# Spreading the sort's digits with TensorE, an iota in PSUM, two pairs of PSUM banks in the factor loop, and the attention's weights fetched at another place

## The chip, the cores and the metric

The kernel runs on one core of one Trainium2 chip. The metric is the time of one execution on the device, in microseconds (us). The engines are PE (TensorE), DVE (VectorE), ACT (ScalarE), POOL (GpSimd) and SP (SyncE, which here only issues DMAs). Each runs its own stream of instructions in order; they meet through semaphores only.

## The reference

The reference is a chain of four graph networks on 3125 nodes and 103125 directed edges (each edge in both directions and a loop at every node), with a residual and a layer norm after each:

```python
edge_index = jnp.stack([src, dst])
x = _layernorm(x + _L0_gnn_ref(x, edge_index, ...))                              # 4 message layers, summed by src
x = _layernorm(x + _L1_gnn_ref(x, edge_attr_64, edge_attr_9, ..., edge_index))   # attention over the edges of a node
x = _layernorm(x + _L2_gnn_ref(x, edge_index, edge_attr_16, ...))                # messages, summed by dst
x = _layernorm(x + _L3_gnn_ref(x, edge_index))                                   # degree-normalised sum
```

In the attention, `wk = mlp2(edge_features, k_w1, k_b1, k_w2, k_b2)` and `wv` likewise depend on the edge alone. The kernel computes both for all edges ahead of the layers; this text calls them the factors. Sums over the edges of a node need the edges ordered by node: the kernel sorts them itself, once by src (order "s") and once by dst (order "d").

## The kernel before

The edges lie as 128 partitions by 806 columns. A sort gives every edge a slot, and POOL scatters one record per edge into a DRAM table, one indirect DMA for each column: 806 for "s" (`scatter_s_pool`, L705) and then 806 for "d" (`scatter_d_pool`, L718). Both are in POOL's stream one after the other; the second also waits for the slots of "d" (`row_set`) and for groups of 62 columns of records (`fields_dve`, fed by `features_sp`).

While POOL scatters "s", the other engines sort "d". A node number is split into its low seven bits (`lo8`) and its block of 128 nodes (`hi8`). There are NT8 = 101 turns of W = 8 columns, twice:

- Totals (`totals_dve`, `totals_pe`): `digits_of` builds two one-hot tiles on DVE (L482 and L484, each comparing `node_iota` with a column), PE adds their products in bank 3.
- Places (`places_pe`, `places_act`, `places_dve`, `places_sp`): for every edge, how many earlier ones have its node. SP fetches rows of 8 x 128 low digits and node numbers from DRAM, the same row to all partitions (`lo_bc`, `node_bc`; L567, L571). DVE makes `oh_loT` from the first (L635), and compares the second with the columns in eight scalar_tensor_tensor instructions (`tied`, L642). PE's prefix (L595, L598) fills bank 4, ACT copies it (`snap`, L610), PE's gather (L587) multiplies `oh_loT` with it into bank 5, and DVE picks from that (`chosen`, `nrank`, `pos8`; L620 to L625). `oh_loT` has one buffer. Turn t works on column group t in stage 0 (`k.live(0)`), t-1 in stage 1 and t-2 in stage 2.

The rows that SP fetches are written to DRAM before the totals: PE turns `lo8` and `node8` (`rows_pe`), DVE copies them out of PSUM (`rows_dve`), SP stores them (`rows_sp`).

Then comes the factor loop (`factor_pe`, `factor_act`), 202 turns of 512 edges, which waits on ACT for `row_set`. Of a group PE makes the transpose (bank 0), the first product (bank 1) and the second product (banks 2 and 3); ACT copies the transpose out (`einT`, L871), applies the relu (`ehid`, L865), copies the second product out (`eo`, L854) and stores it. After the loop PE turns the keys of "s", the nodes are transposed, and the products of layer 0 are made (`node_products`, last transfer L1036). In layer 0, `scatters_end` then holds all engines until the last scatter of "d" has landed (`gone_d`); after it DVE clears `aggT` (L1270), SP fetches a chunk (L1327) and the message loop of layer 0 starts.

In the factor loop the orders within one turn are, on PE: second product of group t-5, first product of t-4, transpose of t-3; on ACT: copy-out and store of t-5, relu of t-4, copy of t-3. The second product's waits are

```python
pe.wait_ge(e_relu.sem, e_relu.n + i + 1)
if k.has(5, 1):
    pe.wait_ge(e_out.sem, e_out.n + i)
```

Between the fourth layer and the attention, all engines pass: the output product (`out_dve`, `out_pe`), `layernorm`, `transpose_nodes`, the turning and storing of the keys of "d" (`keys_pe`, `keys_dve`, `keys_sp`), the weights (`weights1_sp`: 19 transfers of Wq and the two C tensors, 4 small ones, 2 of `xn` to `xr2`, one word of `nodeT`), and a join, after which the q product starts (L1466).

Of the kernel before, what the change touches and what calls it, by code (L numbers as in the profile page):

```python
# [5 lines left out]
ALU = mybir.AluOpType  # L6
# [6 lines left out]
P = 128  # L13
# [4 lines left out]
W = 8  # L18
# [97 lines left out]
def build(nc, x_in, src_in, dst_in, ea16, ea64, ea9, L0_W_in, L0_b_in, L0_eW1, L0_eb1, L0_eW2, L0_eb2, L0_nW1,  # L116
# [3 lines left out]
    with ExitStack() as ctx:  # L120
# [53 lines left out]
        lorow = dram("lorow", [EC8 * P], BF16)  # L174
        noderow = dram("noderow", [EC8 * P])
# [112 lines left out]
        node_bc = [hT[:, j * W * P:(j + 1) * W * P] for j in range(2)]  # L288
# [6 lines left out]
        lot = ts("lot", [P, 7 * P], BF16)  # L295
        nodet = ts("nodet", [P, 7 * P])
        oh_lo = [ts(f"oh_lo{j}", [P, W, P], BF16) for j in range(2)]
        oh_hi = [ts(f"oh_hi{j}", [P, W, NB], BF16) for j in range(2)]
        lo_bc = [ts(f"lo_bc{j}", [P, W * P], BF16) for j in range(2)]
# [4 lines left out]
        earlier = ts("earlier", [P, P])  # L304
# [170 lines left out]
        turned_lo, gathered, rows_kept = sig("oht_set"), sig("local_done"), sig("keys_copied")  # L475
        rows_turned, rows_out = sig("keys_turned"), sig("keys_out")
        lo_in = [sig(f"keys_in{j}") for j in range(2)]
        node_in = [sig(f"feat_in{j}") for j in range(2)]

        def digits_of(k, s_):  # L480
            i, j = k.i(s_), k.buf(s_)
            dve.tensor_tensor(oh_hi[j][:], node_iota[:, 0:NB].unsqueeze(1).broadcast_to([P, W, NB]),  # L482
                              hi8[:, bass.ds(i * W, W)].unsqueeze(2).broadcast_to([P, W, NB]), ALU.is_equal)
            dve.tensor_tensor(oh_lo[j][:], node_iota[:].unsqueeze(1).broadcast_to([P, W, P]),  # L484
                              lo8[:, bass.ds(i * W, W)].unsqueeze(2).broadcast_to([P, W, P]), ALU.is_equal).then_inc(digits.sem, 1)

        def columns_dve():
# [3 lines left out]
            dve.memset(node8[:, EC:EC8], float(NPAD))  # L491
            dve.tensor_scalar(earlier[:], node_iota[:], lane[:, 0:1], None, ALU.is_lt)
# [5 lines left out]

        def rows_pe():

            pe.wait_ge(done.sem, done.n)
            pe.nop(nofuse=True)
            for lo, of in ((4, lo8), (6, node8)):
                for h in range(0, EC8, P):
                    w = min(P, EC8 - h)
                    ins = pe.transpose(PS[0:w, lo * 512 + h:lo * 512 + h + P], of[:, h:h + w], ident[:])
                rows_turned.at(ins)

        def rows_dve():
            dve.wait_ge(rows_turned.sem, rows_turned.n)  # L510
            w = EC8 // P * P
            for lo, to in ((4, lot), (6, nodet)):
                rows_kept.at(dve.tensor_copy(to[:, 0:w], PS[:, lo * 512:lo * 512 + w]))
                rows_kept.at(dve.tensor_copy(to[0:EC8 - w, w:w + P], PS[0:EC8 - w, lo * 512 + w:lo * 512 + w + P]))

        def rows_sp():
            sp.wait_ge(rows_kept.sem, rows_kept.n)
            sp.nop(nofuse=True)
            w = EC8 // P * P
            for to, from_ in ((lorow, lot), (noderow, nodet)):  # L520
                rows_out.at(sp.dma_start(to[0:w * P].rearrange("(h t p) -> t h p", t=P, p=P),
                                         from_[:, 0:w].rearrange("t (h p) -> t h p", p=P)), 16)
                rows_out.at(sp.dma_start(to[w * P:EC8 * P].rearrange("(t p) -> t p", p=P), from_[0:EC8 - w, w:w + P]), 16)
            sp.wait_ge(rows_out.sem, rows_out.n)
            sp.nop(nofuse=True)
# [34 lines left out]
        def places_sp():  # L560
            def turn(k):
                if k.live(0):
                    i, j = k.i(0), k.buf(0)
                    if k.has(0, 2):
# [1650 lines left out]
```

## Time and profile before

| | |
|---|---|
| median of 3 runs | 12728.05 us (12725.08 to 12728.57) |
| profiled execution, its own time | 12736.31 us |
| its span | 12734.5 us |
| PE, DVE, ACT, POOL busy | 73%, 46%, 11%, 65% of the span |
| granted TensorE clock, mean | 0.759 |

The page gives these shares for the whole span, but the change touches two stretches only: 0 to 2452 us, where the edges are sorted and scattered, and 7069 to 7140 us, the passage to the attention. In each the question is which engine's work ends last, so the timeline of the engines is read there, and the granted clock is read for each stretch.

### The profile page before, as it was taken

Reading aid. Unit: us, or ns where it says so; the run is one execution under the profiler, and the core shown is the slowest. Engines: PE = TensorE matmul, PEld = TensorE weight load, DVE = VectorE, ACT = ScalarE, POOL = GpSimd, SP = SyncE. Lnnn points to the kernel's source line nnn. Section 1 sums busy time; section 2 is a strip of 40 time slices with the busy share of each in tenths; the row PEclk is TensorE's granted clock in tenths of the full one; section 3 lists DMA queues with packets and bytes.
Section 4 is the critical chain, followed back from the end, with each engine's and each line's share of the span. In section 5 each row is a group of like instructions: output and inputs, shape, how many; then the busy total and the mean of one; then the engine's idle time right before and its main releaser. Section 6 shows DMA issues by size and latency. Waiting matters only on the chain. (4 is left out here: it accounts for less than half of the span.)

```text
span 12734.5 us, 184073 instructions
## 1 busy us (share of the span) xinstructions
PE 9280.1 (73%) x46241; PEld 7390.3 (58%) x46242; DVE 5831.8 (46%) x14092; ACT 1419.8 (11%) x2535; POOL 8296.8 (65%) x8276
## 2 busy tenths in 40 slices
PE   3777888277767777776777799999993557885333
PEld 1665444266656656665666577777773546774333
DVE  9772000144434444443444355555557764443333
ACT  0002333011111111111111000000000001110000
POOL 4777777777747757774777376777760007775776
PEclk6557898577777777777777799999996658886555
DMA  1343343122222222222222478788882212221111
GB/s 54 104 109 117 133 141 126 41 52 52 51 56 52 52 40 66 52 52 42 52 52 51 112 205 204 205 205 203 205 203 62 87 46 66 63 64 32 26 26 26
DMA packets 818891, 1141.33 MB, mean 90 GB/s; under 512 B 245286, under 2 KB 442294, under 8 KB 817332
## 3 DMA queue, kind: packets, MB, share of 16 engines
q1 hardware_dynamic: 368706, 611.18, 17.8%
q0 software_dynamic: 277888, 340.47, 12.5%
q10 hardware_dynamic: 172146, 187.95, 4.5%
q8 instruction: 60, 0.98, 0.0%
q14 instruction: 91, 0.75, 0.0%
HBM read 939.74 MB, written 199.09 MB: 89 GB/s over the span
## 5 line engine op out<-in xcount | busy, mean ns | idle before, releaser
L1085 POOL DMA_INDIRECT gx_l<-xr,gi_l x4160 | 3999.0, 961 | 2555.6 <-DVE gi_l L1169 1289.9
L1565 PE MATMUL psum<-cw,xa 128*128 128x256 f32 (+1 forms) x8320 | 2117.4, 397 | 0.0
L1565 PEld LDWEIGHTS psum<-cw,xa 128*128 128x128 f32 (+1 forms) x8320 | 1443.5, 189 | 612.2 <-issue 482.4
L1242 PE MATMUL psum<-ptab,oht 128*128 x6656 | 1170.4, 350 | 559.2 <-issue 434.6
L1191 DVE TENSOR_TENSOR aggT_l<-aggT_l,psum 64x128 f32 x4160 | 1158.0, 278 | 878.2 <-DVE aggT_l L1191 731.0
L1242 PEld LDWEIGHTS psum<-ptab,oht 128*128 128x128 f32 x6656 | 1111.6, 261 | 652.5 <-issue 651.5
L705 POOL DMA_INDIRECT slots_s<-rec_s,row_s x806 | 1017.4, 1262 | 400.0 <-issue 395.2
L1203 DVE TENSOR_TENSOR pre_s_l<-psum,gx_l 128x512 f32<-128x512 f32 x520 | 359.7, 692 | 1962.5 <-DMA gx_l<-xr,gi_l 1908.5
L1553 POOL DMA_INDIRECT wkv<-wtab,ei x832 | 905.1, 1088 | 461.1 <-issue 371.8
L1546 POOL DMA_INDIRECT gx<-xr,gi x832 | 787.8, 947 | 405.5 <-issue 252.6
L2123 POOL DMA_INDIRECT gx_l<-xr,gi_l x832 | 800.7, 962 | 332.5 <-issue 237.0
L718 POOL DMA_INDIRECT slots_d<-rows_d,row_d x806 | 785.5, 975 | 245.6 <-issue 245.6
L1097 PE MATMUL psum<-ident,pre_s_l 128*128 128x128 f32 x2080 | 380.4, 312 | 691.2 <-DVE pre_s_l L1203 690.0
L1125 PE MATMUL psum<-w,h_l 128*128 128x128 f32 x4160 | 832.9, 362 | 0.0
L1125 PEld LDWEIGHTS psum<-w,h_l 128*128 128x128 f32 x4160 | 707.6, 257 | 170.2 <-issue 170.2
L1097 PEld LDWEIGHTS psum<-ident,pre_s_l 128*128 128x128 f32 x2080 | 249.9, 156 | 801.2 <-issue 801.1
L1136 PE MATMUL psum<-oh,msg_l 128*64 128x128 f32 x4160 | 670.7, 330 | 0.0
L1632 DVE TENSOR_TENSOR xa<-oh,shb 128x512 f32<-128x512 f32 (+1 forms) x1040 | 661.3, 685 | 7.7 <-DMA shb<-shT 3.6
L1136 PE MATMUL psum<-oh_b_l,msg_l 128*64 128x128 f32 x4160 | 657.8, 325 | 0.8 <-DVE oh_b_l L1180 0.8
L1136 PEld LDWEIGHTS psum<-oh,msg_l 128*64 128x64 f32 x4160 | 601.7, 172 | 44.6 <-issue 28.7
L1136 PEld LDWEIGHTS psum<-oh_b_l,msg_l 128*64 128x64 f32 x4160 | 590.8, 169 | 44.1 <-issue 27.8
L1160 ACT ACTIVATE msg_l<-psum 128x512 f32<-128x512 f32 x520 | 310.6, 597 | 2595.0 <-PE psum L1125 2595.0
(340 smaller groups left out, 11752.0 us busy)
## 6 DMA issues: line engine op xcount, KB each, us to landing
shb<-shT SPq DMA_DIRECT2D x1872, 128.0 KB
kr<-keyrow_s SPq DMA_DIRECT2D x416, 256.0 KB
gx_l<-xr,gi_l POOLq DMA_INDIRECT x4992
wtab<-eo ACTq DMA_DIRECT2D x152, 512.0 KB, 3.1
vtab<-kv ACTq DMA_DIRECT2D x208, 256.0 KB, 2.4
v_in<-vtab SPq DMA_DIRECT2D x104, 512.0 KB, 3.5
hT<-noderow SPq DMA_DIRECT2D x101, 512.0 KB
kr<-keyrow_d SPq DMA_DIRECT2D x208, 128.0 KB
```

Of the source, the lines that this page charges most:

```text
L705: scattered[j].at(pool.indirect_dma_start(slots["s"], bass.IndirectOffsetOnAxis(ap=row["s"][:, c:c + 1], axis=0), rec_s[:, c, :], None, bo ...
L718: gone_d[j].at(pool.indirect_dma_start(slots["d"], bass.IndirectOffsetOnAxis(ap=row["d"][:, g * FC + c:g * FC + c + 1], axis=0), rows_d[:, ...
L1085: pool.indirect_dma_start(gx[j][:, c_, :], None, xr, bass.IndirectOffsetOnAxis(ap=gi[j][:, c_:c_ + 1], axis=0)).then_inc(rows_in[j].sem, 16)
L1125: ins = pe.matmul(bank[2][:, q * P:(q + 1) * P], h1[:, q * P:(q + 1) * P], w2[:], start=False, stop=True, skip_group_check=True)
L1136: ins = pe.matmul(sums(j, t // per), msg[j][:, t * D:(t + 1) * D], ohs[j][:, t, :], start=t % per == 0, stop=(t + 1) % per == 0)
L1191: ins = dve.tensor_tensor(a, a, sums(j, h), ALU.add)
L1242: ins = pe.matmul(bank[0][:, t * D:(t + 1) * D], oht[:, t * P:(t + 1) * P], ptab[:, bass.ds(bl[t // PER["s"]] * D, D)], start=True, stop=True)
L1546: pool.indirect_dma_start(gx2[j][:, t, :], None, xr2, bass.IndirectOffsetOnAxis(ap=gi1[j][:, t:t + 1], axis=0)).then_inc(rows_in1[j].sem, 16)
L1553: pool.indirect_dma_start(wkv[j][:, t, :], None, wtab, bass.IndirectOffsetOnAxis(ap=ei1[j][:, t:t + 1], axis=0)).then_inc(wrows_in[j].sem, 16)
L1565: ins = pe.matmul(bank[2 + p][:, t % 2 * OKV:(t % 2 + 1) * OKV], xa[j][0:n_, c, t * P:(t + 1) * P], cw[0:n_, c, :], start=c == 0, stop=c = ...
L1632: ins = dve.tensor_tensor(xa[j][0:n_, c, :], xT2[j][0:n_, :], shb[j][0:n_, c, :], ALU.mult)
L2123: pool.indirect_dma_start(gx[j][:, c_, :], None, xr, bass.IndirectOffsetOnAxis(ap=gi[j][:, c_:c_ + 1], axis=0)).then_inc(rows_in3[j].sem, 16)
```

## The change

1. Sort, places: the two rows no longer come from DRAM. `rows_pe`, `rows_dve`, `rows_sp` and `places_sp` are gone. `columns_dve` lays both digits out side by side in `dig16` (bf16, the block times 128) and makes small masks (`mine16`, `low16`, `ones16`). In each turn PE turns 16 columns of digits into 16 rows in bank 3 (`in_rows`), DVE multiplies them with `mine16` into `rows16` (16 partitions x 1024), and PE spreads them over the partitions with four products of 512 columns, into banks 6, 7 (`lo_bc`) and 0, 1 (`node_bc`).
2. Sort, digits: `digits_of` reads the iota from a copy in PSUM, bank 2.
3. Factor loop: the second product alternates between banks 2, 3 and 6, 7, and waits for the copy-out of the group two before.
4. Passage to the attention: the keys of "d" and the weights come ahead of the output product, 19 of the transfers are issued by ACT, and the two of `xn` go out between layer norm and transposes.

```diff
             dve.tensor_tensor(oh_hi[j][:], node_iota[:, 0:NB].unsqueeze(1).broadcast_to([P, W, NB]),
->           dve.tensor_tensor(oh_hi[j][:], iota_ps[:, 0:NB].unsqueeze(1).broadcast_to([P, W, NB]),
...
         def places_pe():
             pe.wait_ge(done.sem, done.n)
             def turn(k):
+                if k.live(0):
+                    i = k.i(0)
+                    if k.has(0, 1):
+                        pe.wait_ge(masked.sem, masked.n + i)
+                    pe.nop(nofuse=True)
+                    pe.matmul(bank[3][0:2 * W, 0:P], dig16[:].rearrange("p n d t -> p (n d t)")[:, bass.ds(i * 2 * W, 2 * W)], identb[:],
+                              start=True, stop=True).then_inc(in_rows.sem, 1)
                 if k.live(2):
                     ... (gather of t-2, as before)
                 if k.live(1):
                     ... (prefix of t-1, as before)
+                    pe.wait_ge(masked.sem, masked.n + i + 1)
+                    if k.has(1, 1):
+                        pe.wait_ge(turned_lo.sem, turned_lo.n + i)
+                        pe.wait_ge(tie_set.sem, tie_set.n + i)
+                    pe.nop(nofuse=True)
+                    for h in range(2):
+                        of = rows16[:].rearrange("k t e -> k (t e)")[:, h * 512:(h + 1) * 512]
+                        pe.matmul(lo_bc[:, h * 512:(h + 1) * 512], low16[:], of, start=True, stop=True)
+                        ins = pe.matmul(node_bc[:, h * 512:(h + 1) * 512], ones16[:], of, start=True, stop=True)
+                    ins.then_inc(spread.sem, 1)
...
         def places_dve():
             def turn(k):
+                if k.live(1):
+                    i = k.i(1)
+                    dve.wait_ge(in_rows.sem, in_rows.n + i + 1)
+                    if k.has(1, 1):
+                        dve.wait_ge(spread.sem, spread.n + i)
+                    dve.tensor_tensor(rows16[:], bank[3][0:2 * W, 0:P].unsqueeze(1).broadcast_to([2 * W, W, P]), mine16[:], ALU.mult).then_inc(masked.sem, 1)
                 if k.live(2):
                     ... (chosen, nrank, pos8, as before)
...
                 if k.live(1):
                     i, j = k.i(1), k.buf(1)
-                    dve.wait_ge(lo_in[j].sem, lo_in[j].n + k.uses(1) * 16)
+                    dve.wait_ge(spread.sem, spread.n + i + 1)
                     if k.has(1, 1):
                         dve.wait_ge(gathered.sem, gathered.n + i)
-                    dve.tensor_scalar(oh_loT[:], lo_bc[j][:], lane[:, 0:1], None, ALU.is_equal).then_inc(turned_lo.sem, 1)
+                    dve.tensor_scalar(oh_loT[:], lo_bc, lane[:, 0:1], None, ALU.is_equal).then_inc(turned_lo.sem, 1)
...
+        second_at = (2, 6)
...
-                    if k.has(5, 1):
-                        pe.wait_ge(e_out.sem, e_out.n + i)
+                    if k.has(5, 2):
+                        pe.wait_ge(e_out.sem, e_out.n + i - 1)
                     for h in range(2):
-                        pe.matmul(bank[2 + h][:, :], onesb[:], ...)
+                        pe.matmul(bank[second_at[j] + h][:, :], onesb[:], ...)
...
+        step(dve.memset(no_node[:], -2.0))
+        weights1_act()
+        weights1_sp()
+        keyt_d = kr[0]
+        keys_pe("d", done.n)
+        keys_dve("d", keyt_d)
+        keys_sp("d", keyt_d)
...      (out_dve, out_pe)
         layernorm(xn)
+        x_rows_sp()
         transpose_nodes(xn, xT)
```

## Rows read from the trace of the kernel before

**Rows 1.** One line's instructions: duration min/median/max in ns, first and last start.

```profile
L705 POOL DMA_INDIRECT slots_s<-rec_s,row_s x806: 971/972/143387, 156.8 to 1418.5; - x162
```

**Rows 2.** The same view, for the second scatter.

```profile
L718 POOL DMA_INDIRECT slots_d<-rows_d,row_d x806: 966/972/1212, 1419.8 to 2449.6; - x162
```

**Rows 3.** Timeline, 1068 to 2456 us: start, duration, engine, line, [idle before].

```profile
1068.68 1.00 DVE L678 TENSOR_TENSOR row_d<-rank,member 128x806 int32<-128x806 f32 x1
...
2268.44 2.47 PE L1021 MATMUL psum<-w,hcur 128*128 128x128 f32 x10 [1.36 <-DVE hcur L1007]
...
2452.90 2.73 DVE L1270 MEMSET aggT_l<- 64x3200 f32 x1 [181.46 <-PEq L145]
```

**Rows 4.** Busy time of the places loop: PE, PEld, DVE, ACT, POOL; granted clock; DMA share, GB/s.

```profile
331.70:1065.20 733.50, 531.89 (x2626) 493.18 (x2626) 554.58 (x2324) 35.20 (x101) 579.76 (x505) 0.50 0.39 107
```

**Rows 5.** Timeline, one turn of the places loop, 621 to 630 us.

```profile
621.90 0.37 DVE L620 TENSOR_TENSOR chosen<-psum,oh_hi 128x200 f32<-128x200 f32 x1 [1.58 <-PE psum L587]
...
623.23 1.22 DVE L484 TENSOR_TENSOR oh_lo<-node_iota,pos 128x1024 bf16<-128x1024 f32 x1
...
624.37 0.75 DVE L635 TENSOR_SCALAR hT<-lo_bc,lane 128x1024 f32<-128x1024 bf16 x1
...
625.33 0.35 DVE L642 SCALAR_TENSOR_TENSOR tied<-hT,nodec,earlier 128x128 bf16<-128x128 f32 x1
...
625.47 3.58 PE L587 MATMUL psum<-snap,hT 128*128 128x25 f32 x16 [2.01 <-DVE hT L635]
...
627.25 0.35 DVE L642 SCALAR_TENSOR_TENSOR tied<-hT,nodec,earlier 128x128 bf16<-128x128 f32 x1
...
628.88 1.10 PE L595 MATMUL psum<-snap,ident 128*128 128x225 f32 x2
629.20 0.37 DVE L620 TENSOR_TENSOR chosen<-psum,oh_hi 128x200 f32<-128x200 f32 x1 [1.60 <-PE psum L587]
...
629.77 0.94 PE L598 MATMUL psum<-oh_hi,oh_lo 128*128 128x200 bf16 x7
```

**Rows 6.** The same timeline, 330 us: DVE reads 896 elements of PSUM.

```profile
330.08 1.08 DVE L557 CAST blk_d<-psum 1x896 int32<-1x896 f32 x1 [3.24 <-PE psum L395]
```

**Rows 7.** Timeline of PE in the factor loop: two products of 512 bf16 columns.

```profile
1080.43 1.03 PE L815 MATMUL psum<-kvb,onesb 3*128 3x512 bf16 x2
```

**Rows 8.** Timeline of PE in layer 1, 3005 to 3020 us.

```profile
3005.34 1.07 PE L1097 MATMUL psum<-ident,pre_s_l 128*128 128x128 f32 x4 [3.31 <-DVE pre_s_l L1203]
3006.94 3.67 PE L1242 MATMUL psum<-ptab,oht 128*128 x16 [0.53 <-issue]
...
3017.01 1.99 PE L1242 MATMUL psum<-ptab,oht 128*128 x16 [0.17 <-issue]
```

**Rows 9.** A stretch of the same loop: PE busy, granted clock, DMA share, GB/s.

```profile
3006.00:3014.00 8.00, 7.47 (x32) 0.50 0.22 60
```

**Rows 10.** Timeline of the factor loop on ACT, 1502 us.

```profile
1502.82 1.02 ACT L854 COPY eo<-psum 128x1024 f32<-128x1024 f32 x1 [2.15 <-PE psum L817]
...
1504.51 0.69 ACT L865 ACTIVATE ehid<-psum,kvb 128x512 f32<-128x512 f32 x1 [0.67 <-PE psum L825]
```

**Rows 11.** Waits of PE, 1070 to 2210 us: in total, times, longest.

```profile
PE psum L815 <- ACT ehid L865: 177.9, 200, 1.6
```

**Rows 12.** Timeline, passage to the attention.

```profile
7069.35 0.49 DVE L1394 COPY hcur<-hT 128x640 f32<-128x640 f32 x1 [0.30 <-PEq L145]
...
7099.81 0.33 DVE L908 COPY xc<-xn 128x320 f32<-128x320 f32 x1 [0.38 <-PEq L145]
...
7109.84 0.69 ACT L923 COPY xT<-psum 64x640 f32<-64x640 f32 x1 [1.38 <-PE psum L917]
...
7117.12 5.71 SPq L1440 DMA_DIRECT2D cw<-in_L_gnn_Cqk  x9
...
7130.86 4.05 SPq L1446 DMA_DIRECT2D xr<-xn  x2
...
7140.27 0.49 DVE L1466 COPY ptab<-xT 64x640 f32<-64x640 f32 x1 [26.37 <-PEq L141]
```

More of the change, by code:

```diff
@@ L287, in build @@
         hi8, lo8, node8, pos8 = bucket8, pos8, onesw8, rank8
-        node_bc = [hT[:, j * W * P:(j + 1) * W * P] for j in range(2)]
+        lo_bc, node_bc = PS[:, 6 * 512:8 * 512], PS[:, 0:2 * 512]
         oh_loT = hT[:, 2 * W * P:3 * W * P]
@@ L293, in ts @@
             return sorting.enter_context(nc.sbuf_tensor(name, shape, dt))
[L295 to L296 removed]
+        dig16 = ts("dig16", [P, EC8 // W, 2, W], BF16)
+        identb = ts("identb", [P, P], BF16)
+        mine16 = ts("mine16", [2 * W, W, P], BF16)
+        ones16 = ts("ones16", [2 * W, P], BF16)
+        low16 = ts("low16", [2 * W, P], BF16)
+        eighth = ts("eighth", [2 * W, 2])
+        rows16 = ts("rows16", [2 * W, W, P], BF16)
         oh_lo = [ts(f"oh_lo{j}", [P, W, P], BF16) for j in range(2)]
         oh_hi = [ts(f"oh_hi{j}", [P, W, NB], BF16) for j in range(2)]
[L299 removed]
+        earlier = ts("earlier", [P, P])
         snap = [ts(f"snap{j}", [P, (W + 1) * NB]) for j in range(2)]
@@ L661, in build @@
         first_dve()
-        places_sp()
         places_pe()
@@ L665, in build @@
         places_dve()
-        for x in (digits, prefixed, snapped, turned_lo, gathered, tie_set, column_set):
+        for x in (digits, prefixed, snapped, turned_lo, gathered, tie_set, column_set, in_rows, masked, spread):
             x.n += NT8
         picked.n += 3 * NT8
-        for j in range(2):
-            lo_in[j].n += 16 * len(range(j, NT8, 2))
-            node_in[j].n += 16 * len(range(j, NT8, 2))
+        pe.wait_ge(picked.sem, picked.n)
         dve.wait_ge(picked.sem, picked.n)
@@ L1386, in build, with t1, weights1_act, weights1_sp @@
         net.close()
+        deg = sb("deg", [P, NB])
+        ctx1 = ctx.enter_context(ExitStack())
+        def t1(name, shape, dt=F32):
+            return ctx1.enter_context(nc.sbuf_tensor(name, shape, dt))
+        wq = t1("wq", [D, H * HD])
+        cw = t1("cw", [P, KC, OKV])
+        wo1 = t1("wo1", [P, D])
+        wself = t1("wself", [D, D])
+        gamma = t1("gamma", [P, D])
+        beta = t1("beta", [P, D])
+        qtab = hT
+        attall = t1("attall", [P, TILES["d"] * H])
+        no_node = t1("no_node", [1, 1])
+        xcc = ptab[0:D, 0:CHN]
+        def weights1_act():
+            act.dma_start(wq[:], L1_Wq).then_inc(loaded.sem, 16)
+            for half, C in enumerate((L1_Cqk, L1_Cv)):
+                o = slice(half * 128, (half + 1) * 128)
+                for s in range(S):
+                    act.dma_start(cw[(s % 2) * D:(s % 2 + 1) * D, s // 2, o], C[:, s, :]).then_inc(loaded.sem, 16)
+            loaded.n += 16 * (1 + 2 * S)
+        def weights1_sp():
+            loaded.at(sp.dma_start(wo1[:], L1_W_out), 16)
+            loaded.at(sp.dma_start(wself[:], L1_W_self), 16)
+            loaded.at(sp.dma_start(gamma[:], rows(L1_gamma)), 16)
+            loaded.at(sp.dma_start(beta[:], rows(L1_beta)), 16)
+            sp.wait_ge(done.sem, done.n)
+            sp.nop(nofuse=True)
+            loaded.at(sp.dma_start(nodeT[0:1].rearrange("(a b) -> a b", a=1), no_node[:]), 16)
+        def x_rows_sp():
+            for k in range(2):
+                loaded.at(sp.dma_start(xr2[:, k * D:(k + 1) * D].rearrange("(b p) f -> p b f", p=P), xn[:]), 16)
+        step(dve.memset(no_node[:], -2.0))
[5 more added lines that the diff above has]
+        keys_sp("d", keyt_d)
         summed_up = sig("x_added")
```

115 lines of the change are left out of this document (23 added, 92 removed).

## The prediction

> **What bounds the kernel now.** I read the page's slices first: POOL is busy through the first 2450 us, and PE stands idle for some 180 us of them. Then the timeline of each engine shows who ends last. POOL scatters "s" from 156.8 to 1419 us [rows 1] and "d" from 1419.8 to 2450.6 us [rows 2]. PE's last product of layer 0 starts at 2268.4 us, and DVE then idles 181.5 us until `scatters_end` lets go, at 2452.9 us [rows 3]. So POOL sets the end of this stretch. The other path, sort to factor loop to products, is ready at about 2275 us: 2268.4 + 2.5, then the copy, the store and its landing, some 4 us by the spacing of the last such turns. The slack is 2452 - 2275 = 177 us. Counted from the sort's end at 1069.7 us, which frees the factor loop [rows 3], the rest of that path is 1205 us long.
>
> Within the sort the places loop takes 733.5 us for 101 turns, 7.26 us each, at a granted clock of 0.50, that is 1.2 GHz [rows 4]. One turn is one cycle of dependences [rows 5]: DVE picks and makes digits (621.90 to 624.37) and `oh_loT` (to 625.12), PE gathers (625.47, 3.58 us), DVE picks again at 629.20. The eight `tied` instructions run on DVE while PE gathers: that overlap keeps the turn short.
>
> **The places turn after.** All added waits are in PE's and DVE's streams, so I walk the cycle. In PE's turn t the new `in_rows` product stands first and waits for `masked` of t-1, which DVE's turn t sets with its first instruction, `rows16`. That instruction stands behind the `tied` ones of DVE's turn t-1. Queued behind PE's wait is the gather of t-2, for which DVE waits next; it used to start right after `oh_loT`. So the gather no longer runs beside `tied`: it comes after `tied` and `rows16`. At the other end DVE's `oh_loT` now waits for `spread`, which stands behind gather and prefix on PE. PE and DVE alternate. With the gather's start as zero:
>
> - Gather, then the prefix from 3.41 (628.88 - 625.47); its second part starts 0.89 after and takes 0.97: 5.27 [rows 5].
> - `spread`: four products of 512 bf16 columns. Two took 1.03 us at half clock [rows 7]. At 0.43 us (512 columns at 1.2 GHz) from start to start, four take 1.9 us; the bounds are 1.7 (no start-up) and 2.4 (twice 1.03 and some weight loads left bare). I take 1.9, since `spread` is one unbroken row of them, plus 0.05 for its waits: 7.2.
> - Signal to DVE 0.15 (as 629.05 to 629.20 [rows 5]): 7.35. DVE's picks and digits need 3.6 + 0.15 + 2.5 = 6.25, and are hidden.
> - `oh_loT` now reads PSUM. 1024 elements from SBUF took 0.75, but 896 from PSUM took 1.08 [rows 5, 6], so 1.22 for 1024: 8.6. Bounds 0.75 and 1.3.
> - From `oh_loT`'s end to the first `tied` 0.21 (`nodec` lies there); eight `tied` at 0.27 apart, 2.2 [rows 5]: 11.0. Reading PSUM they may take 0 to 0.03 more each: 896 elements from PSUM in 1.08 and `oh_lo`'s 1024 from SBUF in 1.22 [rows 5, 6] lie on one line of about 1.1 ns an element.
> - `rows16`, 1024 elements per partition and two inputs: 1.22 like `oh_lo` [rows 5] (bounds 0.75 like the old `oh_loT`, and 1.3): 12.25.
> - Signal to PE 0.35 (625.12 to 625.47 [rows 5]), `in_rows` 0.15 (bounds 0.1 and 0.35): 12.75; I take 12.8.
>
> Per turn that is 5.54 us more, for 101 turns 560 us. With the bounds the turn is 12.1 to 13.7, so 490 to 650 us. The clock should stay at half: the places loop had it with PE idle only 2.0 us a turn [rows 4, 5], and now PE idles about 5.3 us in each. In layer 1, after an idle of 3.3 us, the clock was 1.2 GHz through 8 us of nearly solid work [rows 8, 9]; a turn here offers 7.5 us between idles.
>
> **Other edits in the stretch.** The preamble's nine new DVE instructions, none larger than `oh_lo` at 1.22 [rows 5], replace PE's turning of seven blocks for each row and four copy-outs: both sides are some 5 us, the difference at most 5 either way, and I take 0. The digits in the totals read PSUM instead of SBUF: 0 to 0.02 us for each of 202 instructions, so +1 us. The row transfers through DRAM and `places_sp` were hidden (no DVE wait on a DMA in the turn [rows 5]): nothing goes. SP's transfers for the fields move ahead, which spares POOL at most a wait that is not on the path after.
>
> With the iota in PSUM, POOL may be freed: one of its scatters lasted 143.4 us [rows 1], from 178 to 321 us, the very stretch of the totals, and in the places loop 505 scatters took 733.5 us [rows 4] where 806 of "d" took 1031 [rows 2], 1.28 each: 87 us too many. The Trainium skill, "SBUF — State Buffer", § Who interferes with whom, says that a DVE instruction with two SBUF inputs blocks a GpSimd instruction that reads SBUF, and one with at most one SBUF input doesn't; the trace agrees, since the 143.4 us are those in which DVE makes digits without a pause. Whether by that rule "s" ends at 1190 us or without it at 1419 us, it changes nothing here: "d" then waits for the sort, ends at 1630 + 5 + 1031 = 2666 us, ahead of the other path.
>
> Sum: the sort ends at 1069.7 + 560 + 1 = 1631; plus 1205, the products are ready at 2836 instead of the 2452 that POOL set: **+384 us**. The 177 us of slack are used up first; from then on each us of the sort is a us of the kernel.
>
> **Factor loop.** I cost the second pair of banks at nothing. ACT does the copy-out of t-5 before the relu of t-4 in the same turn, so a second product that has waited for its relu finds the former copy-out done. The rows show it: the copy-out ends at 1503.84, the relu at 1505.20 [rows 10], and all 200 of PE's waits, 177.9 us, are put down to the relu [rows 11]. That relu waits behind the copy-out, which waits for the second product; the cycle is untouched.
>
> **Passage to the attention.** The old one is 71 us, from 7069.3 to 7140.3; the transposes end at 7110.5, and keys, weights, `xr2` and `nodeT` fill the last 30 us [rows 12]. After: keys first (wait, seven products, two copies: 3.4 us, from 0.3 + 1.9 + 1.2), output product and layer norm 30.5, transposes 10.7, join about 1: 7114.9. ACT's 19 issues (12 us by SP's 5.71 for nine [rows 12]) lie under the output product and layer norm, in which ACT has one instruction late. The two `xr2` transfers go out from 7103.2, 4.05 us of issue; with the 5.4 us in which everything had landed before (7134.9 to 7140.3) they end at 7112.7, under the transposes. **-25 us**, bounds -20 and -28.
>
> Against the profiled execution: 12736.3 + 384 - 25 = 13095; that execution lies 8.3 us over the median of 12728, so the forecast is **13087 us**, +2.8%.
>
> **Rivals.** (a) The longer bursts bring the clock to 2.4 GHz in the sort. For: `spread` is the densest work this loop has had. Against: the idle of 5.3 us each turn. Then the gather is 1.9 (as 3.67 became 1.99 [rows 8]), prefix 1.0, `spread` 1.05 likewise; DVE's picks become the longer arm: 1.9 + 0.15 + 2.5 = 4.5, and the turn 4.5 + 1.15 + 0.3 + 2.2 + 1.3 + 0.5 = 9.9. Sort +267, products at 2543, +91 - 25: 12794 us. The Trainium skill, "TensorE: Matmul & The Clock Gate", § Part 1: The HAM clock gate, says that a busy PE is given 2.4 GHz; the rows at 0.50 through 73% busy [rows 4] are against leaning on it here. (b) On the faster side: the gather is not held by `rows16` (PE's stream doesn't serialize as I read it), and the turn is the longer of DVE's own 7.3 and PE's 7.5 us, about 8.0 with signals. The sort ends at 1146, products at 2351; POOL, freed, needs 806 x 1.28 us from 156.8 and ends "s" at 1190 and "d" at 2221: -101 - 25, 12602 us. It decides at a turn of 9.25 us: there 1205 + sort's end equals 2452 + 25. Without the freed port it gives the 25 us alone. (c) The second pair of banks does spare PE its wait: -178, 12909 us. Against: [rows 10, 11]. (d) The clock is at full speed in part of the turns: between (a) and the forecast.
>
> **How the numbers follow.** Forecast 0.80, own range 13020 to 13180 (turn bounds -70 and +90). (a) 0.05, (d) 0.05, (b) 0.05, (c) 0.02; 0.03 for a turn longer than the bounds. 12900 to 13190 takes in (c), most of (d) and all but the ends. A measurement of this kernel can tell 0.2%, 25 us: faster 0.05, within 0.02, slower 0.93.
>
> **What would show it.** In the profile after: `oh_loT` released by PE's spread product; `chosen` waiting about 4 us in each turn on L587's successor; a turn of 12.8 us at clock 0.50; the sort ending near 1630; DVE's idle before the clearing of `aggT` gone and POOL idle before it instead; no scatter of 143 us; PE's wait per factor turn still 0.9 us; q starting 46 us instead of 71 after the fourth layer. A places turn under 9.3 us, or a factor turn without PE's wait, would make the prediction wrong.

## The result: slower by 2.7%, close to the forecast, and the profile after

The changed kernel takes 13066.1 us (median of nine runs, 13041.7 to 13151.7) against 12727.8 us for the one before, measured beside it (ten runs, 12725.1 to 12737.7): a ratio of 1.027, 95% interval 1.025 to 1.029. The forecast was 13087 us, range 12900 to 13190.

The profiled execution took 13067.0 us. Its page begins so:

```profile
span 13065.2 us, 184441 instructions
## 1 busy us (share of the span) xinstructions
PE 9494.5 (73%) x46732; PEld 7439.7 (57%) x46733; DVE 6008.8 (46%) x14199; ACT 1420.2 (11%) x2535; POOL 8067.2 (62%) x8276
```

The shares hardly moved (POOL has 65% before and 62% now), so they don't tell what happened. The two scatters do. The view of one line's instructions, of POOL's "s" first, with duration min/median/max in ns and first and last start:

```profile
L692 POOL DMA_INDIRECT slots_s<-rec_s,row_s x806: 971/972/1378, 155.4 to 1184.4; - x162
```

The groups of instructions on POOL (busy us, mean ns, then the engine's idle time before them and its causes):

```profile
L705 POOL DMA_INDIRECT slots_d<-rows_d,row_d x806 | 785.3, 974 | 669.1 <-DVE rows_d L720 423.8 <-issue 245.3
L692 POOL DMA_INDIRECT slots_s<-rec_s,row_s x806 | 784.7, 974 | 398.6 <-issue 397.0 <-DMA slots_s<-rec_s,row_s 1.5
```

No instruction of "s" lasts 143 us any more [rows 1]; "s" ends at 1185 us and not at 1419. But "d", which used to follow without a pause [rows 2], now stands 423.8 us for the sort. POOL was made quicker, and waits. The clearing of `aggT`, the mark where the stretch ends:

```profile
L1259 DVE MEMSET aggT_l<- x4: 2725/2725/2725, 2806.5 to 6299.1; 64x3200 f32 x4
its engine sat idle before it (us, times) until:
  PEq L145: 4.1, 1
```

It begins at 2806.5 us instead of 2452.9, and DVE's idle of 181.5 us before it [rows 3] has shrunk to 4.1 us: all of the slack is used up, and the sort sets the end. That is 353.6 us lost. The sort ends at 1606.9 us instead of 1069.7, by the view of the instruction that makes `row_d`:

```profile
L665 DVE TENSOR_TENSOR row_d<-rank,member x1: 1000/1000/1000, 1605.9 to 1605.9; 128x806 int32<-128x806 f32 x1
```

One turn of the places loop, from the timeline (start, duration, engine, line, [idle before]), answers to [rows 5]:

```profile
801.18 0.37 DVE L614 TENSOR_TENSOR chosen<-psum,oh_hi 128x200 f32<-128x200 f32 x1 [4.42 <-PE psum L565]
...
802.66 0.60 PE L586 MATMUL psum<-rows,low 16*128 16x512 bf16 x1
...
803.91 0.63 PE L587 MATMUL psum<-rows,ones 16*128 16x512 bf16 x1
804.58 1.28 DVE L629 TENSOR_SCALAR hT<-psum,lane 128x1024 f32<-128x1024 f32 x1 [0.84 <-PE psum L587]
...
808.05 0.35 DVE L635 SCALAR_TENSOR_TENSOR tied<-psum,nodec,earlier 128x128 bf16<-128x128 f32 x1
...
808.32 1.21 DVE L608 TENSOR_TENSOR rows<-psum,mine 16x1024 bf16<-16x1024 f32 x1
...
809.79 0.27 PE L555 MATMUL psum<-identb,dig 128*16 128x128 bf16 x1 [5.24 <-DVE rows L608]
...
810.12 3.58 PE L565 MATMUL psum<-snap,hT 128*128 128x25 f32 x16
...
813.84 0.37 DVE L614 TENSOR_TENSOR chosen<-psum,oh_hi 128x200 f32<-128x200 f32 x1 [4.30 <-PE psum L565]
```

Read it downwards: DVE is done with `oh_loT` at 805.86, and before the change PE's gather started 0.35 us later. Here it starts at 810.12, since in PE's queue `in_rows` (L555) is ahead of it, and that waits 5.24 us for `rows16` (L608), which stands behind all eight `tied`. Then DVE in turn waits 4.30 us for the gather. PE and DVE take turns instead of working side by side. `chosen` starts at 343.3 us for the first and 1601.4 us for the last time, 12.58 us a turn on average. The last three turns, with less work, are short (12.18, 8.50 and 8.51 us); the 97 before them take 12.67 us on average. PE's waits, and below them the windows of the places loop and of the factor loop (length, busy time of PE, PEld, DVE, ACT, POOL, granted clock, DMA share, GB/s):

```profile
PE psum L555 <- DVE rows L608: 515.9, 100, 5.4
...
PE psum L804 <- ACT ehid L854: 180.7, 199, 1.6
```

```profile
330.00:1620.00 1290.00, 752.27 (x3152) 549.06 (x3152) 735.10 (x2444) 38.05 (x105) 659.74 (x679) 0.50 0.02 2
1625.00:2765.00 1140.00, 948.87 (x3240) 513.04 (x3238) 20.47 (x71) 438.35 (x607) 773.10 (x794) 0.89 0.40 134
```

The places loop stayed at a granted clock of 0.50, 1.2 GHz. PE's wait for `ehid` in the factor loop is what it was [rows 11], second pair of banks or not.

In the passage to the attention, by the timeline again, the C tensors are fetched under the output product, and what is left on SP are the two transfers of `xn`:

```profile
7427.85 0.88 DVE L1293 SCALAR_TENSOR_TENSOR hT<-psum,c,hT 128x640 f32<-128x640 f32 x1 [4.15 <-PE psum L1279]
...
7429.49 5.85 ACTq L1400 DMA_DIRECT2D cw<-in_L_gnn_Cqk  x9
...
7461.69 3.49 SPq L1414 DMA_DIRECT2D xr<-xn  x2
...
7473.07 0.48 DVE L1464 COPY ptab<-xT 64x640 f32<-64x640 f32 x1 [3.06 <-PEq L141]
```

From the end of the layer's last DVE instruction (7428.73 us) to q's start it takes 44.3 us. In the kernel before, that instruction ends at 7069.04 us and q starts at 7140.27 [rows 12], 71.2 us: 26.9 us gained. 353.6 - 26.9 = 326.7 us of the 330.7 us by which the spans differ; the other 4 us lie in the layers and behind q's start.

### The profile page after: what moved, and what is told of

It is laid out like the page before. It is cut to its first block and busy times, and to the rows that moved or that the text cites. A ratio compares the mean times of both kernels' runs of the same rounds, so it can differ in the third digit from the quotient of the medians.

```text
span 13065.2 us, 184441 instructions
## 1 busy us (share of the span) xinstructions
PE 9494.5 (73%) x46732; PEld 7439.7 (57%) x46733; DVE 6008.8 (46%) x14199; ACT 1420.2 (11%) x2535; POOL 8067.2 (62%) x8276
## 5 line engine op out<-in xcount | busy, mean ns | idle before, releaser
L705 POOL DMA_INDIRECT slots_d<-rows_d,row_d x806 | 785.3, 974 | 669.1 <-DVE rows_d L720 423.8
L692 POOL DMA_INDIRECT slots_s<-rec_s,row_s x806 | 784.7, 974 | 398.6 <-issue 397.0
L1125 PEld LDWEIGHTS psum<-oh,msg_l 128*64 128x64 f32 x4160 | 595.2, 170 | 44.3 <-issue 28.1
```

What stands on the lines that cost most here:

```text
L692: scattered[j].at(pool.indirect_dma_start(slots["s"], bass.IndirectOffsetOnAxis(ap=row["s"][:, c:c + 1], axis=0), rec_s[:, c, :], None, bo ...
L705: gone_d[j].at(pool.indirect_dma_start(slots["d"], bass.IndirectOffsetOnAxis(ap=row["d"][:, g * FC + c:g * FC + c + 1], axis=0), rows_d[:, ...
L1125: ins = pe.matmul(sums(j, t // per), msg[j][:, t * D:(t + 1) * D], ohs[j][:, t, :], start=t % per == 0, stop=(t + 1) % per == 0)
```

## Experiments

### Why the turn is long: the order in PE's queue

`rows_late` is the changed kernel with one PE instruction moved behind the spread.

```diff
             def turn(k):
-                if k.live(0):
-                    i = k.i(0)
-                    if k.has(0, 1):
-                        pe.wait_ge(masked.sem, masked.n + i)
-                    pe.nop(nofuse=True)
-                    pe.matmul(bank[3][0:2 * W, 0:P], dig16[:]...
...
                     ins.then_inc(spread.sem, 1)
+                if k.live(0):
+                    i = k.i(0)
+                    if k.has(0, 1):
+                        pe.wait_ge(masked.sem, masked.n + i)
+                    pe.nop(nofuse=True)
+                    pe.matmul(bank[3][0:2 * W, 0:P], dig16[:]...
```

> The changed kernel with one PE instruction moved: the product in_rows, which turns the digits' rows for the next turn's places, is issued behind the spread and no longer ahead of the gather. Theory (the turn is long because gather and spread wait in PE's queue behind in_rows, which waits for rows16, the last thing but one that DVE does): the gather starts as soon as the chosen nodes are there, the spread ends about 3.6 us sooner, and the turn falls from 12.66 to about 9.1 us; over 101 turns the sort ends 350 us sooner, at about 1255 instead of 1607, and the time is about 13066 - 350 = 12716 us. Rival (the turn is the sum of more work on DVE and PE, whatever the order): nothing to gain, 13066 us and a turn of 12.6 us.

It took 12678.1 us (12658.2 to 12684.2; ratio to the kernel before 0.996, interval 0.994 to 0.997). Its places loop by the timeline:

```profile
703.69 0.35 DVE L635 SCALAR_TENSOR_TENSOR tied<-psum,nodec,earlier 128x128 bf16<-128x128 f32 x1
...
703.94 3.58 PE L558 MATMUL psum<-snap,hT 128*128 128x25 f32 x16 [1.48 <-DVE hT L629]
...
707.66 0.37 DVE L614 TENSOR_TENSOR chosen<-psum,oh_hi 128x200 f32<-128x200 f32 x1 [0.59 <-PE psum L558]
...
711.06 1.28 DVE L629 TENSOR_SCALAR hT<-psum,lane 128x1024 f32<-128x1024 f32 x1 [0.84 <-PE psum L580]
```

The gather starts beside the first `tied` again. The turn is 8.76 us, the sort ends at 1221.1 us, 386 sooner, and the kernel is 388 us quicker: a single instruction's place was worth more than the whole loss. The turn came out shorter than the 9.1 us that I expected, since DVE now waits only 0.59 us for the gather and 0.84 us for the spread; the rest is its own work.

`spread_early` is that kernel with the spread ahead of the prefix.

```diff
                 if k.live(1):
                     i, j = k.i(1), k.buf(1)
+                    pe.wait_ge(masked.sem, masked.n + i + 1)
...
+                    ins.then_inc(spread.sem, 1)
                     pe.wait_ge(digits.sem, digits.n + i + 1)
...
                     ins.then_inc(prefixed.sem, 1)
-                    pe.wait_ge(masked.sem, masked.n + i + 1)
...
-                    ins.then_inc(spread.sem, 1)
```

> The kernel of the run before with in_rows behind the spread (turn 8.75 us, of which DVE waits 0.84 us for the spread and 0.56 us for the gather), and in it one thing more: the spread is issued ahead of the running sums of the turn, not behind them. Theory (what is left of the longer turn is DVE's own new work, rows16 and the slower oh_loT, plus these two waits): the wait of 0.84 us goes, the wait for the gather stays; turn 7.9 us, the sort ends 85 us sooner, at about 1136, and the time is 12678 - 85 = 12593 us. It stays above the kernel before with the iota and the passage alone, since rows16 with 1.21 us and the 0.5 us more of oh_loT are DVE's. Rival (the running sums are then late and the copy of snap with them, so the gather waits): 12678 us or more.

12589.4 us (12578.1 to 12603.5; ratio 0.990, interval 0.988 to 0.991). The timeline:

```profile
704.79 1.27 DVE L629 TENSOR_SCALAR hT<-psum,lane 128x1024 f32<-128x1024 f32 x1
...
706.51 3.58 PE L558 MATMUL psum<-snap,hT 128*128 128x25 f32 x16 [0.49 <-ACT snap L598]
```

The wait in front of `oh_loT` (L629) is gone, as expected; the turn is 7.91 us and the sort ends at 1134.9. The rival is there in part: the gather now waits for the copy of `snap`. What is left over the old 7.26 us is DVE's own: `rows16` with 1.21 us a turn, and `oh_loT` with 1.27 instead of 0.75. That is 1.73 us more work, of which some 1.1 us fall into time in which DVE used to idle (1.60 us before `chosen` [rows 5], 0.53 us here); the rest is the 0.65 us by which the turn is longer. So even in the better order the spread by PE costs DVE more than it did to let SP fetch the rows.

### The second pair of banks

`banks_undone` is the changed kernel with the old factor loop.

```diff
-                        pe.wait_ge(e_out.sem, e_out.n + i - 1)
+                        pe.wait_ge(e_out.sem, e_out.n + i)
...
-                        pe.matmul(bank[second_at[j] + h][:, :], onesb[:], ...)
+                        pe.matmul(bank[2 + h][:, :], onesb[:], ...)
...
```

> The changed kernel with the factor loop of the kernel before: one pair of PSUM banks for the second product. Theory (PE waits for the activation of the turn, not for the bank, so the second pair spares nothing): 13066 us, within 20 us, and PE's wait for ehid stays at about 180 us over 200 turns. Rival (the second pair spares PE its wait): about 178 us slower, 13244 us.

13056.8 us (13042.1 to 13067.7), the changed kernel's 13066 within its own spread; PE's wait for `ehid` is 179.1 us over 200 turns. The second pair of banks is worth nothing here.

### The iota, alone and undone

`iota_alone` is the kernel before with the iota in PSUM.

```diff
+    iota_ps = bank[2][:, 0:P]
...
-    dve.tensor_tensor(oh_hi[j][:], node_iota[:, 0:NB]...
+    dve.tensor_tensor(oh_hi[j][:], iota_ps[:, 0:NB]...
...
-    dve.tensor_tensor(oh_lo[j][:], node_iota[:]...
+    dve.tensor_tensor(oh_lo[j][:], iota_ps...
...
+    dve.tensor_copy(iota_ps, node_iota[:])
...
+    pe.wait_ge(picked.sem, picked.n)
```

The last line keeps PE's next use of that bank behind the places loop.

> The kernel before with one part of the change alone: the one-hots of the sort's totals and places are compared with an iota that lies in PSUM, so their tensor_tensor reads one input in SBUF and not two. Theory (DVE's reads of two SBUF inputs held up GpSimd's scatter for 143.4 us in the totals and 87 us in the places): the scatter of s ends at about 1190 and not at 1419, POOL's path is then no longer the longer one, and the end of the factor loop falls on the path of sort, relabelling and products, at about 2277 instead of 2453: up to 175 us sooner, 12553 us (between 12540 and 12600). Rival (the stall has another cause, or only the scatter's own time counts): the 143 us stay where they are, and the time is 12728 us.

12548.0 us (12530.9 to 12557.5; ratio 0.985, interval 0.984 to 0.987). Scatter "s", and the clearing of `aggT`, each line by its view:

```profile
L708 POOL DMA_INDIRECT slots_s<-rec_s,row_s x806: 966/972/1472, 156.8 to 1213.3; - x162
```

```profile
L1273 DVE MEMSET aggT_l<- x4: 2725/2725/2725, 2279.2 to 5769.1; 64x3200 f32 x4
its engine sat idle before it (us, times) until:
  PEq L145: 4.1, 1
```

The 143 us are gone, POOL is no longer the last, and the mark falls from 2452.9 to 2279.2 us, the other path's end: 173.7 us, which is the 177 us of slack that the prediction had worked out, less 3. The edit that I had costed at nothing inside the change is worth more by itself than the passage, the only other part that was run alone.

`iota_undone` is the changed kernel with the two comparisons on `node_iota` in SBUF again.

```diff
-            dve.tensor_tensor(oh_hi[j][:], iota_ps[:, 0:NB]...
+            dve.tensor_tensor(oh_hi[j][:], node_iota[:, 0:NB]...
...
-            dve.tensor_tensor(oh_lo[j][:], iota_ps...
+            dve.tensor_tensor(oh_lo[j][:], node_iota[:]...
```

> The changed kernel with the one-hots compared with the iota in SBUF again, as in the kernel before; the spread by PE, the passage and the second pair of banks stay. Theory (in the changed kernel the sort, not the scatter of s, sets the end, so the stall comes back and costs nothing): the scatter of s ends at about 1330 to 1420 us instead of 1185, the sort still at about 1607, the time 13066 us within 20 us. Rival (the iota's place is worth the same wherever it is undone): 13066 + 180 = 13246 us.

13050.9 us (13038.5 to 13074.2): not slower, so inside the change the iota is hidden, as the prediction had it. The sort ends 8.2 us sooner (1598.7 us, a turn of 12.49). The view of `nodec`, the small copy in SBUF ahead of `tied` (busy us, mean ns, idle before; 340 to 1600 us), accounts for it, for the changed kernel first and then for `iota_undone`:

```profile
L632 DVE COPY nodec<-onesw 128x8 f32 (+1 forms) x100 | 27.6, 276 | 0.0
L632 DVE COPY nodec<-onesw 128x8 f32 (+1 forms) x100 | 18.1, 181 | 0.0
```

In the changed kernel the copy takes 0.33 us in the median while POOL scatters "s", and 0.16 us after it, when a full turn also falls from some 12.76 us to 12.56. In `iota_undone` it takes 0.16 us in the median beside the same scatter. The difference of 9.5 us in all is that of the two loops, and it lies in the path that sets the end. `banks_undone` has 27.4 us as well, and `undone_shift` 18.2. So the iota in PSUM, which frees POOL, costs this small copy some microseconds inside the change; why the copy is longer beside the scatter in the one kernel and hardly in the other, no run shows. And what the expectation said of the scatter was wrong: it ends at 1234.9 us, and nothing is held. By the timeline of the totals:

```profile
175.09 0.37 DVE L483 TENSOR_TENSOR oh_hi<-node_iota,bucket 128x200 bf16<-128x200 f32 x1 [0.36 <-PE psum L522]
175.15 1.14 POOL L692 DMA_INDIRECT slots_s<-rec_s,row_s  x1 [0.30 <-issue]
175.37 1.22 DVE L485 TENSOR_TENSOR oh_lo<-node_iota,pos 128x1024 bf16<-128x1024 f32 x1
176.50 0.36 DVE L483 TENSOR_TENSOR oh_hi<-node_iota,bucket 128x200 bf16<-128x200 f32 x1
176.60 1.11 POOL L692 DMA_INDIRECT slots_s<-rec_s,row_s  x1 [0.31 <-issue]
```

DVE does the same comparisons from SBUF without a pause, as in the kernel before, yet POOL gets one instruction through in each pair (98 of them from 178 to 316 us, 1.11 us each instead of 0.97). So the two SBUF inputs alone don't explain the 143 us. The next four runs are about this.

### What holds a scatter for 143 us

`shift_one` and `shift_three` are the kernel before with one and three small DVE instructions ahead of the totals; `hi_only` has only the 200-column comparison on PSUM; `undone_shift` is `iota_undone` with six of the small instructions. The diff is that of `shift_one`; `shift_three` has `range(3)` and `undone_shift` `range(6)`. The edit of `hi_only` is that of `iota_alone` without the comparison for `oh_lo`.

```diff
     def totals_dve():
+        for c in range(1):
+            dve.tensor_scalar(earlier[:, 8 * c:8 * c + 8], node_iota[:, 8 * c:8 * c + 8], lane[:, 0:1], None, ALU.is_lt)
```

> The kernel before with one small DVE instruction more (a 128x8 comparison whose result is as it was) between the rows' copies and the totals; the totals themselves still read the iota in SBUF. In the run with only the iota undone, the same totals let one DMA instruction through in each pair of comparisons (1.11 us each) and held none for 143 us. Theory (phase: DVE's back-to-back pairs with two inputs in SBUF can hold a DMA instruction of GpSimd, but whether they do hangs on where in the pair it begins): some 0.2 us later the stall may go; if it does, the scatter of s ends near 1235 to 1330 and the time is near 12550 to 12640 us; if this shift leaves the begin in the same part of the pair, 143 us and 12728 us. Rival (what holds it is something else that only the kernel before has there, such as the transfers to lorow and noderow, and the pairs always lose to it): 143 us for this shift and for the longer one alike, 12728 us.

> As the kernel with one such instruction, but three of them, so that the totals begin some 0.4 to 0.6 us later than in the kernel before. Theory of the phase: one of the two shifts or both are without the stall, near 12550 to 12640 us. Rival (a cause that has nothing to do with the phase): 143 us in both, 12728 us.

> The kernel before with the iota in PSUM for the 200-column comparison alone (0.35 us); the 1024-column one (1.21 us) still reads both inputs from SBUF. Theory (a gap in the reads of two SBUF inputs once a pair is enough to let a DMA instruction in): no stall of more than 2 us, the scatter of s goes at one instruction per pair, 1.41 us, in the totals, and ends near 1240; 12550 to 12570 us. Rival (the long comparison alone holds it): 143 us and 12728 us.

All three behave as the kernel before: 12723.0, 12732.5 and 12718.3 us, ratios of 0.9996, 1.0005 and 0.9996 with intervals of some 0.12 points to either side. The timeline of `shift_one`:

```profile
176.12 0.35 DVE L482 TENSOR_TENSOR oh_hi<-node_iota,bucket 128x200 bf16<-128x200 f32 x1
...
176.15 143.49 POOL L708 DMA_INDIRECT slots_s<-rec_s,row_s  x1 [0.30 <-issue]
```

and of `hi_only`:

```profile
177.05 1.21 DVE L485 TENSOR_TENSOR oh_lo<-node_iota,pos 128x1024 bf16<-128x1024 f32 x1
...
177.45 142.42 POOL L708 DMA_INDIRECT slots_s<-rec_s,row_s  x1 [0.30 <-issue]
```

In `shift_three` one instruction still came through in 1.07 us, and the next was held for 142.39 us. Two expectations fell: neither shift got rid of the hold, and a gap of one comparison with a PSUM input per pair isn't enough to let POOL in. The 1024-column comparison from SBUF is enough to hold it. The rival that the phase has no part in it looked the stronger one by then; the last run is made to tell.

> The changed kernel with the iota in SBUF again, and six small DVE comparisons ahead of the totals, so that these begin about half a microsecond later against GpSimd's instructions. In the same kernel without them a DMA instruction began 0.06 us behind the comparison of 200 columns and none was held; in four kernels made from the one before, one that began 0.03, 0.16, 0.40 and 1.14 us behind it or thereabouts was held for 142 to 143 us. Theory of the phase: with another begin in the pair the hold appears, one instruction of over 100 us, and the scatter of s ends near 1370 us; the time stays near 13060 us, since the sort sets the end. Rival (something in the build of the changed kernel decides it, where its tiles lie or which transfers run, and not the phase): no instruction over 5 us, one per pair of 1.41 us again, and the scatter of s ends near 1235 us; the time is the same.

13064.4 us for the kernel, and in its totals:

```profile
175.56 143.61 POOL L695 DMA_INDIRECT slots_s<-rec_s,row_s  x1 [0.30 <-issue]
175.59 0.36 DVE L483 TENSOR_TENSOR oh_hi<-node_iota,bucket 128x200 bf16<-128x200 f32 x1
175.86 1.22 DVE L485 TENSOR_TENSOR oh_lo<-node_iota,pos 128x1024 bf16<-128x1024 f32 x1
```

The hold is back, and "s" ends at 1368 us. The six instructions moved the begin of the comparisons, and filled the 0.36 us for which DVE had stood idle ahead of them; nothing else in the build is different. So the tiles and transfers of the build alone don't decide it, and that rival falls. What is left is the fraction of a microsecond in which the pairs begin, or chance from one execution to the next, since each of these two builds has one trace, and their times can't tell, because the sort sets the end. Against chance: the kernel before and the four made from it that were held took 12697 to 12742 us in every one of their executions, where 12548 us is the time without a hold. Over all kernels of this case: with the 1024-column comparison from SBUF, one instruction was held for 142 to 144 us in six of seven (the one before, `passage_alone`, `shift_one`, `shift_three`, `hi_only`, `undone_shift`) and not in `iota_undone`; with the iota in PSUM it was held in none of seven, the longest instruction of "s" being 3.8 us. The instruction that was held began 0.03 us ahead of the 200-column comparison (`undone_shift`) or 0.03 us (`shift_one`), 0.16 us (the kernel before and `passage_alone`), 0.68 us (`hi_only`) and 1.14 us (`shift_three`) behind it; in `iota_undone` the first began 0.06 us behind it and the next ones 0.09 to 0.10. (The 0.40 us of the last expectation are counted from the 1024-column comparison of `hi_only`.) If the begin alone decides, what gets through lies in a narrow gap between 0.03 and 0.16 us. Whether it is this begin or DVE's idle time ahead of it that lets an instruction through stays open.

### The passage, and what is best

`passage_alone` is the kernel before with part 4 of the change alone: its edit is the last part of the diff shown ahead of the prediction.

> The kernel before with the last part of the change alone: the attention's weights are fetched while the last layer still runs. Theory: the first product of the attention starts 44 us and not 71 us after the layer's end, 26.8 us sooner, 12701 us (between 12698 and 12706). Rival (the sooner fetch takes DMA time from the layer's gathers, so what is gained in the passage is lost in the layer): 12728 us.

12703.5 us (12697.7 to 12712.1, ten runs; ratio 0.998, interval 0.997 to 0.999): 26 us gained, as in the changed kernel.

`iota_passage` is the kernel before with the edits of `iota_alone` and `passage_alone`.

> The kernel before with the two parts that were quicker by themselves: the iota in PSUM and the attention's weights fetched sooner; no spread, one pair of banks. Theory (they lie on stretches that follow one another): the gains add, 12548 - 26 = 12522 us. Rival (they don't add, because the passage is then bound by something that the first 180 us had covered): 12548 us.

12514.2 us (12507.8 to 12526.6; ratio 0.984, interval 0.982 to 0.985). The gains add. It is also 75 us quicker than `spread_early`, which has the same two edits, the second pair of banks, worth nothing, and the spread by PE in its better order: the sort ends at 1065.9 us here and at 1134.9 there.

`bias_first` is that kernel with one wait of PE moved.

```diff
     if k.live(5):
-        pe.wait_ge(e_relu.sem, e_relu.n + i + 1)
         if k.has(5, 1):
             pe.wait_ge(e_out.sem, e_out.n + i)
         for h in range(2):
             pe.matmul(bank[2 + h][:, :], onesb[:], ...)
+        pe.wait_ge(e_relu.sem, e_relu.n + i + 1)
         for t in range(EW):
```

> As the kernel with iota and passage alone, but in the factor loop PE issues the two bias products of the second product before it waits for the activation, not behind that wait; still one pair of banks. Theory (the 0.9 us that PE waits each turn are for ehid, and work that doesn't need ehid can fill them): 0.4 to 0.6 us less for each of 202 turns, some 80 to 120 us of the factor path; but GpSimd's scatter of d ends only 33 us ahead of that path, so the time falls by no more than about 33 us, to 12490 us (between 12480 and 12510). Rival (PE then waits for the bank, since there is one pair, and the second pair is needed after all): no gain, 12522 us, with the wait now for eo.

12497.0 us (12481.9 to 12503.8; ratio 0.982, interval 0.980 to 0.984), the quickest of all. A factor turn by the timeline:

```profile
1704.45 0.60 PE L817 MATMUL psum<-kvb,onesb 3*128 3x512 bf16 x2
...
1705.37 1.99 PE L820 MATMUL psum<-kvw,ehid 128*128 128x256 f32 x8 [0.32 <-ACT ehid L868]
...
1708.91 0.60 PE L817 MATMUL psum<-kvb,onesb 3*128 3x512 bf16 x2
```

and the mark:

```profile
L1273 DVE MEMSET aggT_l<- x4: 2725/2725/2725, 2246.0 to 5743.7; 64x3200 f32 x4
its engine sat idle before it (us, times) until:
  PEq L145: 198.1, 1
```

The turn is 4.46 us where a turn of the kernel before at full clock takes 5.08 (1500.26 to 1505.34 us), and PE's wait for `ehid` is 72.5 us instead of 176.6, with one pair of banks. DVE's idle before the mark is back with 198.1 us: POOL is last again, as expected.

Those 198 us are more than 0.6 us for each of 202 turns, 121 us, can give. The windows from 1200 to 1500 us, of `bias_first` and of `iota_passage` (columns as above), show the rest:

```profile
1200.00:1500.00 300.00, 275.39 (x1068) 146.81 (x1066) 6.55 (x22) 143.98 (x200) 228.69 (x235) 1.00 0.51 175
1200.00:1500.00 300.00, 254.46 (x832) 138.01 (x832) 6.76 (x22) 112.53 (x156) 228.60 (x235) 0.86 0.42 142
```

The granted clock is 1.00 in `bias_first`, that is 2.4 GHz throughout, from 1200 to 1980 us. In `iota_passage` it is 0.86 to 0.91, so the clock is at 1.2 GHz in part of the loop, and a turn takes 5.67 us on average. The last turn of the factor loop starts at 1982.2 us instead of 2217.4, 235 us sooner. One moved wait brought both, the shorter idle of PE in each turn and the full clock, in one trace of each kernel. Only 33 to 40 of these 235 us reach the mark (2246.0 against 2279.2 in `iota_alone` and 2285.5 in `iota_passage`), since POOL ends there. The medians differ by 17 us only, about as much as four runs of one of these kernels differ among themselves, so of this last step the mark is surer than the time.

## Why the prediction was right, and where it was off

- Who is last: right. The slack of 177 us was used up first (`iota_alone` measured it from the other side, 173.7 us), and POOL's gain was hidden.
- The gather behind `rows16`: right, and shown by `rows_late`, since with `in_rows` moved the loss is gone. The decision point of rival (b), a turn of 9.25 us, can be placed as well: at 8.76 the kernel was 50 us quicker than before.
- The turn: 12.8 us forecast, 12.67 measured for a full turn, 12.58 with the last three. The turn shown takes 12.66 us, from a gather's start at 797.46 to the next at 810.12. The spread ended at 7.08 where I had 7.2, and the signal to DVE took 0.04 and not 0.15. Then `oh_loT` took 1.28 and not 1.22, the first `tied` came 0.29 us behind it and not 0.21 (the small copy `nodec`), and the `tied` stayed 0.27 us apart in spite of PSUM. The signal to PE took 0.26 and not 0.35, and `in_rows` 0.33 and not 0.15. So the sum is closer than its terms: the errors go both ways and nearly cancel. The forecast put the sort's end 24 us too late: about 13 us from the 97 full turns and 9 from the three short ones, which I had priced as full ones, with the preamble's 3.9 us beside them.
- The path behind the sort: 1205 us forecast, 1199.6 measured (2806.5 - 1606.9). The same stretch varies from 1187 to 1220 us over the traces (see the last section), so an agreement within 5 us is partly luck.
- Preamble: 0 forecast. The places loop started at 327.8 us and not 331.7, a gain of 3.9, inside the 5 either way.
- Passage: -25 forecast, -26.9 measured in the trace, -26 by `passage_alone`.
- The total: in the traces the miss is 28 us (13095 against 13067.0). In the medians it is 21 us, since I took off 8.3 us by which the profiled execution before lay over its median, and after the change the profiled one lies 0.9 us over it. That part is luck.
- Rivals (a) and (d), the clock: the places loop stayed at 0.50, so neither came. The Trainium skill, "TensorE: Matmul & The Clock Gate", § Part 1: The HAM clock gate, speaks for a busy PE getting 2.4 GHz; here 58% busy over 1290 us didn't bring it, nor did 73% before [rows 4].
- Rival (c), the banks: fell with `banks_undone`. PE's wait was for the activation, and `bias_first` shows that work which doesn't need the activation fills it. The reason that I gave is not quite what the rows say: in [rows 10] the relu had been idle for 0.67 us until PE's first product (L825), which follows the second product in PE's queue, and not until the copy-out. The cycle runs through PE's own order and the relu, and the copy-out isn't in it. The rival's price of 178 us also left the clock out: in `bias_first` PE waited 104 us less, and the loop ended 235 us sooner.
- The reason given for POOL's 143 us was only half right. I took it that two SBUF inputs on DVE hold a scatter; the Trainium skill, "SBUF — State Buffer", § Who interferes with whom, says so for GpSimd instructions that read SBUF. Six of seven kernels agree; `iota_undone` does not, where the same inputs cost POOL 0.14 us for each instruction and no hold. The sum didn't hang on it.

## What to carry to other kernels

When a wait is put at the head of an in-order queue, ask first what stands behind it and what the waited-for instruction stands behind: here one small product ahead of the gather cost 386 us, and its place, not its work, was the loss. Cost each part of a bundle as it would be alone too: the part that was hidden in this bundle was worth 180 us by itself. When a path was shortened, read where it ends itself, and not only the mark behind it: 235 us of gain in the factor loop showed as 33 to 40 us there. A buffer is worth doubling only if the profile puts the wait down to that buffer; a wait for something else is filled by moving work in front of it.

## What was not expected of the hardware

- A DMA instruction of POOL can be held by DVE for as long as DVE goes on without a pause (142 to 144 us), or pass at 1.11 us each beside the very same DVE instructions. Between the two kernels that differ in this alone, the DVE instructions began about 0.5 us apart, with one trace of each. With one of DVE's inputs in PSUM, at the same duration of 1.21 us, it was held in none of seven kernels.
- A small DVE copy in SBUF (128x8, `nodec`) takes 0.33 us in the median beside POOL's scatter in the changed kernel, and 0.16 us once the scatter has ended.
- A wait of PE of 0.85 us in each turn can cost more than itself: in `bias_first`, where most of it is gone, the granted clock was 1.00 through the factor loop and the loop ended 235 us sooner; in the thirteen other kernels it was 0.88 to 0.91 there.
- The same stretch from the sort's end to the mark took 1187.2 us in the profile of `banks_undone`, 1199.6 in that of the changed kernel, 1208.5 in `iota_undone`, 1211.0 in `iota_alone` and 1219.6 in `iota_passage`, at a granted clock of 0.88 to 0.91 in the factor loop. In the kernel before POOL covers it. That fits the runs of the changed kernel being spread over more than those of the kernel before (110 us against 13), and its longest run having a mean granted clock of 0.722 where the others have 0.751 to 0.755; but no run was made to show that the one comes from the other.
